# Rounding the first layers of a shared-and-experts stage into three products, with a new order of its steps

## The chip, the cores and the metric

One core of one Trainium2 chip runs the whole kernel. The metric is the device time of one execution in microseconds; each version is timed several times and the median is given. TensorE is called PE here, VectorE DVE, ScalarE ACT, GpSimd POOL, and the queue that loads TensorE's stationary operand PEld.

## What is computed

The input x holds 64 graphs of 128 nodes with 128 features, in fp32. Eight blocks follow each other; each normalises x over its features and adds its result to x. The change is in the sixth, a shared network and four experts:

```python
def _L2_ffn_ref(x, sW1, sb1, sW2, sb2, sW3, sb3, eW1, eb1, eW2, eb2, eW3, eb3, gW, gb):
    h = relu(x @ sW1 + sb1); h = relu(h @ sW2 + sb2); shared = h @ sW3 + sb3
    # four experts: 128 -> 128 -> 64 -> 128
    h = relu(einsum('baf,efh->ebah', x, eW1) + eb1)
    h = relu(einsum('ebah,ehg->ebag', h, eW2) + eb2)
    all_out = einsum('ebag,ego->ebao', h, eW3) + eb3
    gates = softmax(x @ gW + gb)
    topv, topi = top_k(gates, 2)
    return shared + sum of the two chosen experts, weighted by softmax(topv)
...
x = x + _L2_ffn_ref(_layernorm(x), ...)
```

The five first layers (one shared, four experts) all multiply the same normalised x by a 128x128 weight.

## The kernel before

x stays in on-chip memory for the whole kernel. A stage handles four graphs at a time (a group, 4 x 128 = 512 columns); there are 16 groups, in 8 iterations of two (g = 0 and 1), and in each iteration every engine runs a fixed list of steps. This text numbers the groups n = 0 to 15. The stage of this case is number 5 (PH_TWO), after a graph-attention stage (4) and before another (6).

The steps of stage 5 for one group, with the name that the order uses:

- `stats`, `mom` (DVE), `rstd` (POOL, two small instructions), `shift` (DVE), `apply` (ACT, four instructions): the normalisation.
- `xnT` (PE, four transposes into a bank of PSUM that the gate logits use too), `xcp` (ACT) copies the result to the tile `xnt`.
- `lg` (PE): the gate logits, eight short products. `g0` to `g23` (DVE): the choice of two experts, 24 small steps, each waiting for the one before; `ex1` (ACT) stands between `g2` and `g3`, and `ex2` (ACT) between `g17` and `g18`.
- `h1_0` to `h1_4` (PE): the five first layers, one fp32 product of 128x128 by 128x512 each, into two PSUM banks in turn. `r1_0` to `r1_4` (ACT) apply bias and relu, and free the bank.
- `h2_s`, `h2_a`, `h2_b` (PE) and `r2_s`, `r2_a`, `r2_b` (ACT): the second layers.
- `gb0`, `gb1` (PE) spread the gate weights over partitions once `g23` is done; `mul0`, `mul1` (DVE) multiply them in.
- `gT` (PE) and `gtc` (ACT) transpose the gates for the bias product; `out` (PE) is the third layers with the bias; `upd` (DVE) adds to x.

The order on each engine is planned offline: `TWO_PLAN` gives every step a time for group 0, group 1 comes `TWO_EVERY` later, and `run_phases` sorts all steps of an engine by that time, modulo two times `TWO_EVERY`. A step whose time lies beyond the period is done for an earlier group, so the plan also says how deep the groups overlap. Every engine executes its list strictly in that order; a step whose semaphore is not yet there blocks all behind it. The times of the plan have no other effect.

The first `xnT` of a stage waits until the whole stage before has updated x; all steps of other engines for the first group may run ahead.

The last steps of a stage are put out after its loop, merged with the first steps of the next; `before[k]()` puts out one-time work of stage k ahead of these. A stage's loop runs `ITER - parts` times, where `parts` is the number of periods that one iteration's steps span.

In stage 3 the kernel already uses the method of the change: `split_down1`, `split_high` and `split_low` round fp32 values to the format fp32r ("high"), subtract to get the rest ("low"), and line 1355 multiplies three times with fp32r operands (high x high, high x low, low x high).

Of the kernel before, what the change touches and what calls it, by code (L numbers as in the profile page):

```python
# [89 lines left out]
at_ids ssm_conv ssm_tap ssm_sh0 ssm_sh1 ssm_sh2 ssm_dt ssm_dtx ssm_dte ssm_dtl ssm_dts ssm_tri ssm_tanhx  # L90
ssm_tanhb ssm_silux ssm_silub ssm_z ssm_tz ssm_gz ssm_xt ssm_xd ssm_cb ssm_seg ssm_dec ssm_m ssm_y ssm_yg
ssm_sq ssm_yt ssm_ytc ssm_o""".split()

CONSTS = """bf rows folds a score ones count names names_all mask mask_rest fill_zero fill wide_v down1_high
down1_low packed""".split()

# [3 lines left out]
def program(nc, x_in, adj_in, small_in, down1_in, big3_in, out):  # L100
# [8 lines left out]
    with ctx:  # L109
# [354 lines left out]
        def ssm_pe():  # L464
# [40 lines left out]
            def xt0(pe, i, g):  # L505
                pe.wait_ge(sem["ssm_silux"], nth_group(i, g, 1, 1))
# [19 lines left out]
            def cb(pe, i, g):  # L526
                pe.wait_ge(sem["ssm_silub"], nth_group(i, g, 1, 1))
# [189 lines left out]
        def ssm_dve():  # L717
# [67 lines left out]
            def dts(dve, i, g):  # L785
                dve.wait_ge(sem["ssm_dtl"], nth_group(i, g, 1, 1))
# [15 lines left out]
            def silux(dve, i, g):  # L802
                dve.wait_ge(sem["ssm_tanhx"], nth_group(i, g, 1, 1))
                dve_.scalar_tensor_tensor(out=A[g][:, 0:2 * W], in0=Bb[g][:, 0:2 * W], scalar=1.0, in1=A[g][:, 0:2 * W],  # L804
                                          op0=ALU.add, op1=ALU.mult).then_inc(sem["ssm_silux"], 1)

            def silub(dve, i, g):
                dve.wait_ge(sem["ssm_tanhb"], nth_group(i, g, 1, 1))
# [6 lines left out]
                ins.then_inc(sem["ssm_silub"], 1)  # L815

# [1621 lines left out]
        def combine(dve):  # L2438
            for i in range(ITER):
                dve.wait_ge(turn("loaded_y", i % 2), 32 * (i // 2 + 1))  # L2440
                for c in range(2):
# [31 lines left out]
                   "T5.3 D1.2 P0 T5.3 D1.2 P0 T5.3 D1.2 P0 D1.2 P3.0")  # L2473
        TWO_PLAN = ("stats:0.00 mom:1.87 rstd:2.97 shift:4.57 apply:4.89 xnT:6.53 xcp:7.15 lg:7.89 h1_0:8.07 g0:8.51 "
# [374 lines left out]
```

## Time and profile before

| | |
|---|---|
| median of 3 runs | 2572.98 us (2571.04 to 2573.22) |
| the profiled execution, its time | 2577.39 us |
| the profiled execution, its span | 2575.6 us |
| PE busy | 2221.6 us, 86% of the span |
| DVE busy | 1517.7 us, 59% |
| ACT busy | 1254.2 us, 49% |
| POOL busy | 877.9 us, 34% |
| stage 5, from its first `xnT` to that of stage 6 | 1502.48 to 1746.58, 244.1 us |

The profile is of one execution, and the span runs from its first instruction to its last. A matmul of fp32 appears as two records. Matmuls overlap in the pipeline, so their durations add up to more than the time they take; the distance from start to start is what counts. PEclk is the granted clock of TensorE as a share of 2.4 GHz.

### The profile page before, as it was taken

How to read it: one execution, taken by the hardware profiler on the slowest of the kernel's cores; microseconds unless marked ns; L12 is line 12 of the kernel's file. 1: busy time of each engine (PE TensorE's matmuls, PEld its weight loads, DVE VectorE, ACT ScalarE, POOL GpSimd, SP SyncE). 2: the span in 40 equal slices, each digit the busy share in tenths (PEclk: the TensorE clock that was granted, in tenths of full speed). 3: DMA queues.
4: the chain of work that ended last, by engine and by line, in shares of the span. 5: the costliest groups of instructions: out<-in, count | busy, mean ns of one | idle time of the engine just before them, and what ended most of it. 6: DMA issues, size and time to landing. Idle time of an engine off the chain costs nothing.

```text
span 2575.6 us, 50308 instructions
## 1 busy us (share of the span) xinstructions
PE 2221.6 (86%) x15988; PEld 1689.2 (66%) x15988; DVE 1517.7 (59%) x5970; ACT 1254.2 (49%) x3404; POOL 877.9 (34%) x1068
## 2 busy tenths in 40 slices
PE   4889989979997999999998989999788886599990
PEld 3767777756765667766766755557556564488880
DVE  4767877779995334333333744446556664566655
ACT  3856666569993101111110855548477775234430
POOL 1133333311110333232334200002127676566660
PEclk8989999989997989888888999999799997799995
DMA  6191000010000000000001000000000001122217
GB/s 195 66 412 66 0 0 0 4 46 19 18 12 1 1 1 0 0 0 0 0 0 67 2 1 1 0 0 1 1 2 31 30 25 36 57 73 69 71 47 196
DMA packets 57576, 99.81 MB, mean 39 GB/s; under 512 B 6462, under 2 KB 41284, under 8 KB 57088
## 3 DMA queue, kind: packets, MB, share of 16 engines
q1 hardware_dynamic: 45056, 70.62, 7.9%
q0 software_dynamic: 12416, 27.89, 3.5%
q8 instruction: 55, 0.90, 0.1%
q14 instruction: 49, 0.40, 0.1%
HBM read 42.36 MB, written 58.20 MB: 39 GB/s over the span
## 4 chain that ended last, share of the span: by engine, by line
PE 70%; DVE 9%; ACT 9%; issue 4%; DMA 3%; POOL 3%; DVEq 0%; ACTq 0%; SPq 0%; POOLq 0%
PE ps L1355 15%; PE ps L2249 7%; PE ps L2258 4%; PE ps L1328 3%; PE ps L1321 3%; ACT A L1119 2%; PE ps L366 2%; DMA x<-x_dram 2%; PE ps L383 2%; PE ps L368 2%; PE ps L359 1%; DVE xn L292 1%; PE ps L1048 1%; DVE A L804 1%; PE ps L1582 1%
## 5 line engine op out<-in xcount | busy, mean ns | idle before, releaser
L277 POOL TENSOR_TENSOR vare<-moments,small 128x4 f32<-128x4 f32 x112 | 22.6, 202 | 774.8 <-DVE moments L272 774.6
L1433 POOL TENSOR_TENSOR B<-B 128x512 f32<-128x512 f32 (+2 forms) x192 | 158.6, 826 | 320.6 <-DVE B L1387 309.3
L1355 PE MATMUL ps<-big_rounded,A_rounded 128*128 128x512 f32 x512 | 207.9, 406 | 0.0
L2325 POOL DMA_INDIRECT y<-late x160 | 158.4, 990 | 99.0 <-ACT late L2286 60.6
L1387 DVE TENSOR_TENSOR B<-ps,gsm 128x512 f32<-128x512 f32 x128 | 81.7, 685 | 179.0 <-PE ps L1355 179.0
L306 ACT ACTIVATE xn<-x,shift,rstd 128x128 f32 (+1 forms) x320 | 131.2, 483 | 95.2 <-DVE shift L298 95.2
L1119 ACT ACTIVATE A<-A,row 128x128 f32<-128x128 f32 x512 | 160.9, 392 | 15.0 <-DVE row L1177 13.5
L1355 PE MATMUL ps<-big_rounded,odd_and_o_rounded 128*128 128x512 f32 x512 | 165.2, 405 | 0.0
L2249 PE MATMUL ps<-B_rounded 128*114 128x512 f32 (+1 forms) x480 | 158.2, 411 | 3.2 <-DVE B_rounded L2398 1.6
L331 ACT ACTIVATE xnt<-ps 128x512 f32<-128x512 f32 x16 | 9.6, 597 | 303.2 <-PE ps L322 303.2
L2416 DVE TENSOR_TENSOR A<-ps,C 114x512 f32<-114x512 f32 (+1 forms) x120 | 82.6, 688 | 103.1 <-ACT C L2280 103.1
L2280 ACT ACTIVATE C<-ps 114x512 f32<-114x512 f32 (+1 forms) x120 | 71.8, 598 | 104.3 <-PE ps L2249 102.5
L254 DVE BATCH_NORM_STATS2 stats<-x 128x6 f32 (+1 forms) x512 | 110.3, 280 | 13.8 <-DMA x<-x_dram 8.4
L1177 DVE CUSTOM_DVE_ANT_0 A<-ps,C 128x128 f32<-128x128 f32 x512 | 114.4, 285 | 6.1 <-issue 5.9
L2258 PEld LDWEIGHTS ps<-xn,A 114*128 114x128 f32 (+1 forms) x960 | 113.3, 191 | 5.6 <-DVE A L2416 1.9
L1355 PEld LDWEIGHTS ps<-big_rounded,A_rounded 128*128 128x128 f32 x512 | 100.3, 196 | 25.3
L280 POOL TENSOR_TENSOR rstd<-vare,small 128x4 f32<-128x4 f32 x112 | 113.2, 1011 | 8.8
L1355 PEld LDWEIGHTS ps<-big_rounded,odd_and_o_rounded 128*128 128x128 f32 x512 | 99.7, 195 | 24.2
L2258 PE MATMUL ps<-xn,A 114*128 114x128 f32 (+1 forms) x960 | 113.7, 274 | 1.4 <-DVE A L2416 1.4
L1048 PE MATMUL ps<-small,A 128*128 128x128 f32 x512 | 83.5, 287 | 13.0 <-ACT A L1119 7.4
L2249 PE MATMUL ps<-B_rounded,odd_and_o_rounded 128*114 128x512 f32 (+1 forms) x240 | 94.6, 394 | 0.0
L2249 PEld LDWEIGHTS ps<-B_rounded 128*114 128x114 f32 (+1 forms) x480 | 79.9, 178 | 21.9 <-DVE B_rounded L2398 2.0
(463 smaller groups left out, 6105.1 us busy)
## 6 DMA issues: line engine op xcount, KB each, us to landing
rows<-late SPq DMA_DIRECT2D x1, 34056.0 KB, 88.3
A<-y SPq DMA_DIRECT2D x16, 512.0 KB, 6.1
big<-big_dram SPq DMA_DIRECT2D x1, 4264.0 KB, 13.1
C<-adj_dram SPq DMA_DIRECT2D x16, 256.0 KB, 2.8
out_dram<-x SPq DMA_DIRECT2D x8, 512.0 KB, 3.8
small<-small_dram SPq DMA_DIRECT2D x1, 4017.5 KB, 12.7
y<-late POOLq DMA_INDIRECT x160, 2.3
big<-down_dram SPq DMA_DIRECT2D x1, 2048.0 KB, 8.0
```

Of the source, the lines that this page charges most:

```text
L254: ins = dve_.bn_stats(stats[:, g, e, :], xg(i, g, e))
L280: pool_.tensor_tensor(rstd[:, g, :], vare[:, g, :], s("minus_half")[:, 0:GRAPHS], ALU.pow)\
L306: ins = act_.activation(xn[g][:, e, :], xg(i, g, e), ACT.Identity, bias=shift[:, g, e:e + 1], scale=rstd[:, g, e:e + 1])
L1048: ins = pe_.transpose(slot(ring(f"pt{hf}{c}"), j), slot(A[hf], 4 * c + j), s("ident"))
L1119: ins = act_.activation(slot(A[hf], n), slot(A[hf], n), ACT.Exp, bias=row[:, hf, n:n + 1], scale=-1.0)
L1177: ins = dve_.tensor_tensor_reduce(out=slot(A[hf], n), in0=slot(SCORES[j], e * 2 + p), in1=slot(bias1[g], 2 * hf + e), scale=-1.0, scalar=3 ...
L1355: ins = pe_.matmul(PS[g][(2, 0)[e % 2] + b][:, :], h, w[:, j * 2 * W + b * W:j * 2 * W + (b + 1) * W], start=j == 0 and n == 0, stop=j == ...
L1433: pool_.tensor_tensor(t[:, 0:half], t[:, 0:half], t[:, half:2 * half], ALU.add)\
L2249: ins = pe_.matmul(bank[0:m, :], w, f, start=n == 0, stop=n == 2)
L2258: ins = pe_.matmul(slot(y_bank(at[1]), q), hidden(at, c)[0:m, q * N:(q + 1) * N], w2_in[at[1] % 2][0:m, c * C:(c + 1) * C], start=c == 0, ...
L2325: pool.indirect_dma_start(y_dram, bass.IndirectOffsetOnAxis(ap=where, axis=0), y_out[b % 4][:, q * C:(q + 1) * C], None, bounds_check=2 * ...
L2416: dve_.tensor_tensor(hidden(at, c)[0:m, :], UP[c][1][0:m, :], SILU[c][0:m, :], ALU.mult)\
```

## The change

The five first layers no longer multiply in fp32. DVE gets two new steps, `xh` (a copy of `xnt` to fp32r) and `xl` (the rest), and each `h1_` step becomes three fp32r products accumulated in the same bank. `h1_0` and `h1_1` wait for `xl` in place of the copy `xcp`. The weights are split once, by `split_first2` on DVE, put out at the end of stage 4's loop. The tiles used (`odd_and_o`, the second half of `late`) are free in stage 5. All 60 steps have new times in the plan, `TWO_EVERY` is 13.35 in place of 9.39, and an iteration's steps span three periods, not two. Some semaphores of the second stage (ssm) are merged with each other; its instructions and their order stay.

```diff
+        w_high2, w_low2 = (late_r[:, B * C // 2 + n * 5 * N:B * C // 2 + (n + 1) * 5 * N] for n in range(2))
+        xh2 = [odd_and_o_r[:, 2 * g * W:(2 * g + 1) * W] for g in range(NG)]
+        xl2 = [odd_and_o_r[:, (2 * g + 1) * W:(2 * g + 2) * W] for g in range(NG)]
+
+        def split_first2(dve):
+            parts = (("s1", 0, N), ("e1", N, 5 * N))
+            for name, a, b in parts:
+                ins = dve_.tensor_copy(w_high2[:, a:b], s(name))
+            ins.then_inc(sem["const"], 1)
+            dve.wait_ge(sem["const"], const("two_high"))
+            for name, a, b in parts:
+                ins = dve_.tensor_tensor(w_low2[:, a:b], s(name), w_high2[:, a:b].bitcast(F32), ALU.subtract)
+            ins.then_inc(sem["const"], 1)
...
             def h1_1(pe, i, g):
-                pe.wait_ge(sem["xnt_ready"], upto(PH_TWO, i, g))
+                pe.wait_ge(sem["two_xl"], nth_group(i, g, 1, 1))
                 if g or not first(i):
                     pe.wait_ge(sem["two_r1"], nth_group(i, g, 5, 0))
-                pe_.matmul(H1[(g + 1) % 2][:, :], s("e1")[:, 0:128], xnt[g][:, :], start=True, stop=True).then_inc(sem["two_h1"], 1)
+                parts = ((w_high2, xh2[g]), (w_high2, xl2[g]), (w_low2, xh2[g]))
+                for n, (w, moved) in enumerate(parts):
+                    ins = pe_.matmul(H1[(g + 1) % 2][:, :], slot(w, 1), moved, start=n == 0, stop=n == 2)
+                ins.then_inc(sem["two_h1"], 1)
...
+            def xh(dve, i, g):
+                dve.wait_ge(sem["xnt_ready"], upto(PH_TWO, i, g))
+                dve_.tensor_copy(xh2[g], xnt[g][:, :]).then_inc(sem["two_xh"], 1)
+
+            def xl(dve, i, g):
+                dve.wait_ge(sem["two_xh"], nth_group(i, g, 1, 1))
+                dve_.tensor_tensor(xl2[g], xnt[g][:, :], xh2[g].bitcast(F32), ALU.subtract).then_inc(sem["two_xl"], 1)
...
+        TWO_PLAN = ("stats:0.00 mom:0.21 shift:1.40 rstd:1.49 apply:4.17 xnT:5.14 xh:8.46 xl:9.26 xcp:10.37 lg:13.05 "
+                    "h1_0:15.13 g0:16.49 g1:17.25 g2:17.34 ex1:17.63 r1_0:17.89 g3:19.42 g4:19.82 g5:20.00 g6:20.27 "
+                    "g7:20.32 g8:20.57 h1_1:22.25 g9:22.79 g10:23.38 r1_1:23.52 h1_2:23.52 g11:23.55 h2_s:23.82 "
+                    "g12:24.10 g13:24.42 g14:24.50 ex2:24.51 h1_3:24.68 g15:24.97 g16:25.32 g17:25.78 g18:25.99 "
+                    "g19:26.55 h1_4:26.62 g20:26.63 r1_2:26.90 g21:27.02 r1_3:27.40 h2_a:27.65 g22:27.78 g23:27.82 "
+                    "gb0:28.41 r2_s:28.43 h2_b:29.75 r1_4:30.42 r2_a:30.55 gb1:31.10 mul0:31.22 r2_b:32.07 gtc:33.21 "
+                    "mul1:33.68 gT:34.70 out:35.92 upd:42.97 ")
+        TWO_EVERY = 13.35
```

Sorted modulo the period, the new plan gives each engine this list per group (n is the group whose `xnT` opens it):

```
PE    xnT(n) gT(n-2) h1_1(n-1) out(n-2) h1_2(n-1) h2_s(n-1) h1_3(n-1) lg(n) h1_4(n-1) h2_a(n-1) gb0(n-1) h1_0(n) h2_b(n-1) gb1(n-1)
ACT   apply(n) ex1(n-1) r1_0(n-1) r2_b(n-2) gtc(n-2) r1_1(n-1) xcp(n) ex2(n-1) r1_2 r1_3 r2_s r1_4 r2_a(n-1)
DVE   stats(n) mom(n) g21-g23(n-2) shift(n) upd(n-3) g0-g2(n-1) mul0(n-2) g3-g7(n-1) mul1(n-2) g8(n-1) xh(n) xl(n) g9-g20(n-1)
```

Before, PE's list was `xnT(n) h2_b(n-1) lg(n) h1_0(n) h1_1(n) gb0(n-1) gb1(n-1) gT(n-1) h1_2(n) h1_3(n) h2_s(n) h1_4(n) out(n-1) h2_a(n)`.

## Rows read from the trace of the kernel before

**Rows 1.** Windows of stage 5: length, busy PE, PEld, DVE, ACT, POOL, then PEclk.

```profile
1502.48:1529.70 27.22, 26.08 (x119) 14.06 (x119) 11.41 (x67) 13.88 (x29) 2.42 (x4) 0.86 0.00 1
1529.70:1723.14 193.44, 193.44 (x1185) 111.88 (x1183) 90.41 (x481) 98.00 (x208) 15.71 (x26) 1.00 0.00 0
1723.14:1746.58 23.44, 21.95 (x156) 13.76 (x155) 10.11 (x46) 9.40 (x19) 1.21 (x2) 1.00 0.01 1
```

**Rows 2.** Timeline of PE, one period: start, duration, engine, line, tiles, records.

```profile
1633.86 0.66 PE L1491 MATMUL ps<-small,xn 128*128 128x128 f32 x4
...
1635.46 1.06 PE L1497 MATMUL ps<-small,xnt 128*128 128x4 f32 x8
1636.37 1.10 PE L1504 MATMUL ps<-xnt,small 128*128 128x512 f32 x2
...
1638.27 1.09 PE L1554 MATMUL ps<-small,gsm 128*64 128x128 f32 x16
...
1640.28 1.02 PE L1514 MATMUL ps<-xnt,small 128*128 128x512 f32 x2
...
1642.86 1.02 PE L1522 MATMUL ps<-xnt,small 128*128 128x512 f32 x2
1643.81 1.12 PE L1578 MATMUL ps<-small,C 16*128 16x512 f32 x2
...
1647.73 1.08 PE L1535 MATMUL ps<-A,small 128*64 128x512 f32 x4
1648.74 0.66 PE L1491 MATMUL ps<-small,xn 128*128 128x128 f32 x4
```

**Rows 3.** Timeline of PE in stage 3: first and last of 34 fp32r products.

```profile
1134.51 0.39 PE L1355 MATMUL ps<-big_rounded,A_rounded 128*128 128x512 f32 x1
...
1142.19 0.40 PE L1355 MATMUL ps<-big_rounded,A_rounded 128*128 128x512 f32 x1
```

**Rows 4.** Groups of DVE in stage 3 (busy, mean ns of one): splitting into fp32r.

```profile
L1416 DVE TENSOR_TENSOR A_rounded<-A,odd_and_o_rounded 128x512 fp32r<-128x512 f32 x12 | 7.7, 685 | 0.0
L1409 DVE CAST odd_and_o_rounded<-A 128x512 fp32r<-128x512 f32 x12 | 4.5, 421 | 0.0
```

**Rows 5.** Timeline of DVE in stage 4, behind the loop's last steps.

```profile
1485.37 0.18 DVE L438 RECIPROCAL inv<-tot 128x4 f32<-128x4 f32 x1 [0.53 <-ACT A L412]
1487.39 0.29 DVE L426 CUSTOM_DVE_ANT_0 B<-ps,C 128x128 f32<-128x128 f32 x1 [1.85 <-PE ps L383]
```

**Rows 6.** Timeline of DVE in stage 5: `stats`; first and last of eleven gate steps.

```profile
1637.77 0.87 DVE L254 BATCH_NORM_STATS2 stats<-x 128x6 f32 x4 [0.43 <-issue]
...
1641.81 0.17 DVE L1264 TENSOR_TENSOR gsm<-gsm 128x16 f32<-128x16 f32 x1
...
1643.89 0.16 DVE L1456 TENSOR_TENSOR gsm<-gsm 128x4 f32<-128x4 f32 x1
```

**Rows 7.** Timeline of ACT and POOL: a relu, `apply`; the second step of `rstd`.

```profile
1638.67 0.69 ACT L1640 ACTIVATE B<-ps,small 128x512 f32<-128x512 f32 x1
...
1643.72 1.63 ACT L306 ACTIVATE xn<-x,shift,rstd 128x128 f32 x4
...
1508.31 1.01 POOL L280 TENSOR_TENSOR rstd<-vare,small 128x4 f32<-128x4 f32 x1
```

**Rows 8.** Windows around the start of stage 5.

```profile
1499.00:1502.48 3.48, 0.12 (x2) 0.03 (x1) 1.30 (x7) 1.65 (x4) 1.21 (x2) 0.60 0.00 0
1502.48:1509.50 7.02, 6.33 (x16) 3.86 (x17) 1.68 (x12) 1.28 (x2) 1.21 (x2) 0.50 0.00 1
1509.50:1516.00 6.50, 6.05 (x21) 2.21 (x19) 3.01 (x19) 5.54 (x12) 0.00 (x0) 0.96 0.00 0
```

**Rows 9.** Timeline of PE, DVE and PE at the end of stage 5.

```profile
1741.83 1.09 PE L1578 MATMUL ps<-small,C 16*128 16x512 f32 x2 [0.67 <-DVE B L1667]
...
1745.84 0.69 DVE L1671 TENSOR_TENSOR x<-ps,x 128x512 f32<-128x512 f32 x1 [2.29 <-PE ps L1582]
...
1746.58 0.65 PE L351 MATMUL ps<-small,xn 128*128 128x128 f32 x4 [0.78 <-DVE x L1671]
```

More of the change, by code:

```diff
@@ L89 @@
 two_gb two_mul at_var at_root at_shift at_score at_max at_exp at_pt at_ptc at_inv at_raw at_bc at_rstdc
[L90 to L95, printed above, removed]
+at_ids ssm_conv ssm_tap ssm_sh0 ssm_sh1 ssm_sh2 ssm_dt ssm_dtx ssm_dts ssm_tri ssm_z ssm_tz ssm_gz ssm_xt
+ssm_xd ssm_cb ssm_seg ssm_dec ssm_m ssm_y ssm_yg ssm_sq ssm_yt ssm_ytc ssm_o ssm_tanh ssm_silu ssm_dte two_xh
+two_xl""".split()
+CONSTS = """bf rows folds a score ones count names names_all mask mask_rest fill_zero fill wide_v down1_high down1_low
+two_high two_low packed""".split()
 TURNS = """mha_adj gate_step expert_gated expert_y expert_sum at_scat at_idx big_scat loaded_y""".split()
@@ L505, in xt0 @@
             def xt0(pe, i, g):
-                pe.wait_ge(sem["ssm_silux"], nth_group(i, g, 1, 1))
+                pe.wait_ge(sem["ssm_silu"], nth_group(i, g, 2, 1))
                 pe.wait_ge(sem["ssm_gz"], nth_group(i, g, 2, 2))
@@ L526, in cb @@
             def cb(pe, i, g):
-                pe.wait_ge(sem["ssm_silub"], nth_group(i, g, 1, 1))
+                pe.wait_ge(sem["ssm_silu"], nth_group(i, g, 2, 2))
                 if g or not first(i):
@@ L653, in dtl @@
             def dtl(act, i, g):
-                act.wait_ge(sem["ssm_dte"], nth_group(i, g, 1, 1))
-                act_.activation(gsm[g][:, 3, 0:BH], gsm[g][:, 2, 0:BH], ACT.Ln, bias=1.0).then_inc(sem["ssm_dtl"], 1)
+                act.wait_ge(sem["ssm_dte"], nth_group(i, g, 2, 1))
+                act_.activation(gsm[g][:, 3, 0:BH], gsm[g][:, 2, 0:BH], ACT.Ln, bias=1.0).then_inc(sem["ssm_dte"], 1)
             def tanhx(act, i, g):
@@ L661, in tanhx @@
                     act.wait_ge(sem["ssm_o"], nth_group(i, g, 1, -1))
-                act_.activation(Bb[g][:, 0:2 * W], A[g][:, 0:2 * W], ACT.Tanh).then_inc(sem["ssm_tanhx"], 1)
+                act_.activation(Bb[g][:, 0:2 * W], A[g][:, 0:2 * W], ACT.Tanh).then_inc(sem["ssm_tanh"], 1)
             def tanhb(act, i, g):
                 act.wait_ge(sem["ssm_sh2"], nth_group(i, g, 3, 3))
-                act_.activation(Bb[g][:, 2 * W:3 * W], A[g][:, 2 * W:3 * W], ACT.Tanh).then_inc(sem["ssm_tanhb"], 1)
+                act_.activation(Bb[g][:, 2 * W:3 * W], A[g][:, 2 * W:3 * W], ACT.Tanh).then_inc(sem["ssm_tanh"], 1)
             def tz0(act, i, g):
@@ L681, in dec0 @@
                 act.wait_ge(sem["ssm_seg"], nth_group(i, g, 4, 1))
-                act.wait_ge(sem["ssm_silux"], nth_group(i, g, 1, 1))
+                act.wait_ge(sem["ssm_silu"], nth_group(i, g, 2, 1))
                 act_.activation(Bb[g][:, 0 * W:1 * W], SSM_SEG[:, :], ACT.Exp).then_inc(sem["ssm_dec"], 1)
@@ L785, in dts @@
             def dts(dve, i, g):
-                dve.wait_ge(sem["ssm_dtl"], nth_group(i, g, 1, 1))
+                dve.wait_ge(sem["ssm_dte"], nth_group(i, g, 2, 2))
                 if not first(i):
@@ L802, in silux @@
             def silux(dve, i, g):
-                dve.wait_ge(sem["ssm_tanhx"], nth_group(i, g, 1, 1))
+                dve.wait_ge(sem["ssm_tanh"], nth_group(i, g, 2, 1))
                 dve_.scalar_tensor_tensor(out=A[g][:, 0:2 * W], in0=Bb[g][:, 0:2 * W], scalar=1.0, in1=A[g][:, 0:2 * W],
-                                          op0=ALU.add, op1=ALU.mult).then_inc(sem["ssm_silux"], 1)
+                                          op0=ALU.add, op1=ALU.mult).then_inc(sem["ssm_silu"], 1)
             def silub(dve, i, g):
-                dve.wait_ge(sem["ssm_tanhb"], nth_group(i, g, 1, 1))
+                dve.wait_ge(sem["ssm_tanh"], nth_group(i, g, 2, 2))
                 if not first(i):
@@ L814, in silub @@
                                                     in1=A[g][r, 2 * W:3 * W], op0=ALU.add, op1=ALU.mult)
-                ins.then_inc(sem["ssm_silub"], 1)
+                ins.then_inc(sem["ssm_silu"], 1)
             def gz0(dve, i, g):
@@ L1477, in slot4 @@
             return t[:, q * W:(q + 1) * W]
+        late_r = rounded("late", [128, B * C])
+        w_high2, w_low2 = (late_r[:, B * C // 2 + n * 5 * N:B * C // 2 + (n + 1) * 5 * N] for n in range(2))
[10 more added lines that the diff above has]
+            ins.then_inc(sem["const"], 1)
         def pair(g, p):
@@ L1500, in h1_0 @@
             def h1_0(pe, i, g):
-                pe.wait_ge(sem["xnt_ready"], upto(PH_TWO, i, g))
+                if first(i) and g == 0:
+                    pe.wait_ge(sem["const"], const("two_low"))
+                pe.wait_ge(sem["two_xl"], nth_group(i, g, 1, 1))
                 if g or not first(i):
                     pe.wait_ge(sem["two_r1"], nth_group(i, g, 5, -1))
-                pe_.matmul(H1[(g + 0) % 2][:, :], s("s1"), xnt[g][:, :], start=True, stop=True).then_inc(sem["two_h1"], 1)
+                parts = ((w_high2, xh2[g]), (w_high2, xl2[g]), (w_low2, xh2[g]))
@@ L1506, in h1_1 @@
+                for n, (w, moved) in enumerate(parts):
+                    ins = pe_.matmul(H1[(g + 0) % 2][:, :], slot(w, 0), moved, start=n == 0, stop=n == 2)
+                ins.then_inc(sem["two_h1"], 1)
             def h1_1(pe, i, g):
-                pe.wait_ge(sem["xnt_ready"], upto(PH_TWO, i, g))
+                pe.wait_ge(sem["two_xl"], nth_group(i, g, 1, 1))
                 if g or not first(i):
                     pe.wait_ge(sem["two_r1"], nth_group(i, g, 5, 0))
-                pe_.matmul(H1[(g + 1) % 2][:, :], s("e1")[:, 0:128], xnt[g][:, :], start=True, stop=True).then_inc(sem["two_h1"], 1)
+                parts = ((w_high2, xh2[g]), (w_high2, xl2[g]), (w_low2, xh2[g]))
@@ L1512, in h1_2 @@
+                for n, (w, moved) in enumerate(parts):
+                    ins = pe_.matmul(H1[(g + 1) % 2][:, :], slot(w, 1), moved, start=n == 0, stop=n == 2)
+                ins.then_inc(sem["two_h1"], 1)
             def h1_2(pe, i, g):
                 pe.wait_ge(sem["two_r1"], nth_group(i, g, 5, 1))
-                pe_.matmul(H1[(g + 2) % 2][:, :], s("e1")[:, 128:256], xnt[g][:, :], start=True, stop=True).then_inc(sem["two_h1"], 1)
+                parts = ((w_high2, xh2[g]), (w_high2, xl2[g]), (w_low2, xh2[g]))
@@ L1516, in h1_3 @@
+                for n, (w, moved) in enumerate(parts):
+                    ins = pe_.matmul(H1[(g + 2) % 2][:, :], slot(w, 2), moved, start=n == 0, stop=n == 2)
+                ins.then_inc(sem["two_h1"], 1)
             def h1_3(pe, i, g):
                 pe.wait_ge(sem["two_r1"], nth_group(i, g, 5, 2))
-                pe_.matmul(H1[(g + 3) % 2][:, :], s("e1")[:, 256:384], xnt[g][:, :], start=True, stop=True).then_inc(sem["two_h1"], 1)
+                parts = ((w_high2, xh2[g]), (w_high2, xl2[g]), (w_low2, xh2[g]))
@@ L1520, in h1_4 @@
+                for n, (w, moved) in enumerate(parts):
+                    ins = pe_.matmul(H1[(g + 3) % 2][:, :], slot(w, 3), moved, start=n == 0, stop=n == 2)
+                ins.then_inc(sem["two_h1"], 1)
             def h1_4(pe, i, g):
                 pe.wait_ge(sem["two_r1"], nth_group(i, g, 5, 3))
-                pe_.matmul(H1[(g + 4) % 2][:, :], s("e1")[:, 384:512], xnt[g][:, :], start=True, stop=True).then_inc(sem["two_h1"], 1)
+                parts = ((w_high2, xh2[g]), (w_high2, xl2[g]), (w_low2, xh2[g]))
@@ L1524, in h2_s @@
+                for n, (w, moved) in enumerate(parts):
+                    ins = pe_.matmul(H1[(g + 4) % 2][:, :], slot(w, 4), moved, start=n == 0, stop=n == 2)
+                ins.then_inc(sem["two_h1"], 1)
             def h2_s(pe, i, g):
@@ L1672, in upd @@
                     .then_inc(sem["x_new"], 1)
-            return {"mul0": mul0, "mul1": mul1, "upd": upd, "stats": lambda d, i, g: ln_stats(d, PH_TWO, i, g),
-                    "mom": lambda d, i, g: ln_moments(d, PH_TWO, i, g), "shift": lambda d, i, g: ln_shift(d,
-                    PH_TWO, i, g), **{f"g{n}": step for n, step in enumerate(gate_chain(ONE_N, two_ops))}}
+            return {"xh": xh, "xl": xl, "mul0": mul0, "mul1": mul1, "upd": upd, "stats": lambda d, i,
+                    g: ln_stats(d, PH_TWO, i, g), "mom": lambda d, i, g: ln_moments(d, PH_TWO, i, g),
+                    "shift": lambda d, i, g: ln_shift(d, PH_TWO, i, g), **{f"g{n}": step for n,
+                    step in enumerate(gate_chain(ONE_N, two_ops))}}
         def two_pool():
@@ L2473, in program @@
                    "T5.3 D1.2 P0 T5.3 D1.2 P0 T5.3 D1.2 P0 D1.2 P3.0")
-        TWO_PLAN = ("stats:0.00 mom:1.87 rstd:2.97 shift:4.57 apply:4.89 xnT:6.53 xcp:7.15 lg:7.89 h1_0:8.07 g0:8.51 "
[6 rows of a table removed]
-        TWO_EVERY = 9.39
+        TWO_PLAN = ("stats:0.00 mom:0.21 shift:1.40 rstd:1.49 apply:4.17 xnT:5.14 xh:8.46 xl:9.26 xcp:10.37 lg:13.05 "
[6 rows of a table added]
+        TWO_EVERY = 13.35
         AT_PLAN = ("stats:0.00 mom:2.80 pw:3.83 w:4.53 apply:6.06 sr:6.75 xnT:7.79 r0:8.11 xcp:9.51 rm0:12.34 "
```

4 lines of the change are left out of this document (2 added, 2 removed), and 6 rows, old and new, of the table TWO_PLAN.

## The prediction, made before the change was run

> **What bounds the kernel now.** I read the page first: PE is busy for 86% of the span and carries 70% of the chain that ended last. Then I cut stage 5 into windows, from its first `xnT` to the first `xnT` of stage 6, because both wait for all of the stage before and so nothing of PE's work crosses them. They are 244.10 us apart [rows 1]: 27.22 for the first two groups, 193.44 for thirteen more, 23.44 from the last `xnT` to the next stage. In the long middle PE is busy for all of it at the full clock, while DVE has 90 and ACT 98 of 193 us. So the middle is PE's own issue time and nothing else: a period per group of 193.44 / 13 = 14.88 us, which the timeline shows again (1633.86 to 1648.74 [rows 2]). DVE and ACT matter there only if a step of theirs comes late. In the first 27 and the last 23 us it is the other way round: there latencies count too.
>
> **The products.** An fp32 product of 512 columns takes 0.86 us, start to start: three follow each other (`h1_2`, `h1_3`, `h2_s`) from 1640.28 to 1642.86 [rows 2]. Their recorded durations (1.02) overlap and are not the price. An fp32r product of the same shape has its row in stage 3: 33 intervals between 1134.51 and 1142.19, 7.68 / 33 = 0.233 us, at the full clock nearly throughout [rows 3]. Three make 0.70. So each of five first layers saves 0.16 us, and a group 0.79. The gain is that small because three products take the place of what costs 3.7 of them.
>
> The Trainium skill ("FP8 and Floating Point Precision", the part on precision) describes true fp32 as four passes of high and low parts through the array. Its page "TensorE: Matmul & The Clock Gate" (Wait — 56ns, not 53.3ns?) gives a warm product of 512 columns 215.7 ns; by that the five layers would save 5 x (0.86 - 0.65) = 1.05 us a group. The trace has 0.233 for this very form, and the sum goes by the row.
>
> **What the order does to PE.** The period before holds small overheads where one kind of step meets another: `h1_0` and `h1_1` take 1.90 together (1636.37 to 1638.27 [rows 2]) and not 1.72, `h1_4` before `out` 0.95. Steps on 64 of the array's columns beside full ones show them too: `xnT` with `h2_b` behind it takes 1.60. The new list has about as many such seams, one more by my count (`gb0`, `h1_0`, `h2_b` alternate between kinds); I add 0.06. New period: 14.88 - 0.79 + 0.06 = 14.15 us, if PE never waits. Bounds: 14.0 if seams go away, 14.35 if each mixed pair costs another 0.1.
>
> **Does PE wait in the middle?** I walk one period, `xnT(n)` at 0, each step by its row. PE: `gT` 0.6, `h1_1` 0.7, `out` 1.5, `h1_2` 5.4, `h2_s` 6.1, `h1_3` 7.0, `lg` 7.7, `h1_4` 8.6, `h2_a` 9.5, `gb0` 10.5, `h1_0` 11.4, `h2_b` 12.2, `gb1` 13.2, next `xnT` 14.15. ACT: `r1_1` from 1.6, then `xcp` to 2.9 (a step of 512 columns is 0.6 to 0.69 us [rows 7]). DVE: `xh` 0.42 and `xl` 0.69 [rows 4], to 4.0; this is where the change adds a wait, because `g9` to `g20` of the group before are queued behind `xh`, which waits for `xcp`. A gate step takes 0.21 us (ten intervals in 2.08 [rows 6]), so `g17` is done at 5.9, `ex2` at 6.1, and `r1_2`, queued behind `ex2` on ACT, at 6.8; `h1_4` needs it at 8.6. `g20` 6.8, `stats` and `mom` (0.87 and some 0.5 [rows 6]) 8.1, `g23` 8.7; `gb0` needs it at 10.5. `rstd` on POOL takes 1.3 (its second step 1.01 [rows 7]), so `shift` 9.6, `upd` 10.3, `g0` to `g2` 11.0. ACT does `r2_a` to 11.2 and `apply` (1.63 [rows 7]) to 12.8; the next `xnT` needs it at 14.15. `mul0` goes to 12.2, `ex1` to 12.9, `g7` to 14.0, `mul1` (behind `gb1`) to 15.0; `gtc` (behind `gT`) to 15.4; `out` needs both at 15.65. The least slack is that of `gtc`, 0.3 us; all others have 0.6 or more. DVE's load grows from about 7 to 8.1 us of 14.15. So the middle stays PE's: 13 x 14.15 = 183.95, against 193.44.
>
> **The start.** It is deeper now, and DVE puts `stats(1)` behind `xh(0)` and `xl(0)`, and `g0(0)` behind `shift(1)`. The clock granted is half at the start, because PE had idled (0.50 for 7 us from 1502.48, then 0.96 [rows 8]). From `xnT(0)`: copy done 1.75, `lg` to 3.5, `h1_0(0)` (0.43 each at half clock) to 4.8. DVE meanwhile: `xl` 2.9, `stats` and `mom` 4.3, `rstd` 5.6, then `apply(1)` to 7.5, so PE idles 2.8 us before `xnT(1)`, where before it was never idle that long. `h1_1`, `h1_2`, `h2_s`, `h1_3` take it to about 13.5, partly at half clock, `lg(1)` to 14.4. `g17(0)` stands behind `xl(1)` and is done at 14.2; so `ex2`, `r1_2`, and `h1_4(0)` at 15.2, a wait of nearly 1 us. Then `h2_a` to 17.0, a short wait for `g23(0)` (17.1), and `gb0`, `h1_0(1)`, `h2_b`, `gb1` to 20.8. I take 21.3 for `xnT(2)`, against 27.22: less work was done ahead of it, and it comes back at the end. If the clock is still half to the end of this stretch, 25.2.
>
> **The end.** From `xnT(15)`: the full list once, 14.15; then `gT`, `h1_1` 0.92; `out` 3.92 [rows 2]; `h1_2`, `h2_s`, `h1_3`, `h1_4` 0.70 + 0.86 + 0.70 + 0.80; `h2_a` 1.01; `gb0`, `gb1`, `gT` 2.01 [rows 2]; `h2_b` 1.01; a wait for `mul1` 0.75; the last `out` to its `upd` 4.01 and on to stage 6 0.74 [rows 9]. Sum 31.6, against 23.44: the last group now lies a whole `out` and five layers behind.
>
> **The split of the weights.** Two casts and two subtractions of 128 and 512 columns: 0.42 + 0.69 [rows 4], and 0.1 to 0.2 for each short one, some 1.4 us. They stand ahead of the step at 1485.37 [rows 5], in idle time of 0.53 us, with 1.85 us more before 1487.39, where DVE waits for PE. I cost them at nothing; with that cover gone, 1.4. The merged semaphores of stage 2 count the same steps in the same order: nothing.
>
> **Sum.** 21.3 + 183.95 + 31.6 = 236.85, against 244.10: 7.25 us less. The profiled execution took 2577.39 us (span 2575.6 and 1.8 around it), so it would take 2570.1. The median of the runs is 4.4 below that execution; the gain is the same number of steps, so 2572.98 - 7.25 = 2565.7, say 2566.
>
> **Rivals.**
> 1. *The clock takes the gain back.* Stage 5 starts at half clock, and the new start has an idle stretch in it and short `lg` products around it. For it: 0.50 lasted 7 us even with dense products [rows 8]. Against: once up, it stayed at 1.00 for 194 us [rows 1]. Price 4 us, and with the weights' split in the open 1.4 more: 2570 to 2572, no change that can be told.
>    The Trainium skill ("TensorE: Matmul & The Clock Gate", Part 1) says the array is throttled by default and activity releases it; the rows agree, with 0.50 after idling.
> 2. *The seams shrink.* The new order packs better than I count, period 13.9: 13 x 0.25 + 1 = 4 us more, 2561.
> 3. *DVE's new wait reaches PE (slower).* `xh` waits for `xcp` with half of the gate chain behind it. If `xcp` came late by more than the slack, `ex2`, `r1_2`, `h1_4` and `gb0` would all slip, every period. `gtc` could do it too, at 0.3. A wait of 0.5 us per period eats the gain (7.25 / 14), one of 0.9 makes 2578. For it: the walk has many links and each adds a semaphore's latency of under 0.1. Against: 1.7 us of slack on the chain through `xh`.
>
> **How the numbers follow.** A measurement of this kernel tells 0.2%, 5.1 us, from no change. My case, a gain of 5.2 to 9: 0.48. Rival 2, more: 0.12. Rival 1 and halfway cases: 0.27. Rival 3 and the like: 0.13. So faster 0.60, same 0.27, slower 0.13. The range takes in rival 2's 2561, less one for the bound of 14.0, and the lower part of rival 3: 2560 to 2576. My own case alone is 2563 to 2568.
>
> **What would show it.** An `h1_` step of three records 0.233 apart; a period of 14.1 to 14.2 with PE busy throughout; DVE's `xh` right behind `xcp`; a start of 21 and an end of 32 us. It is wrong if PE shows idle time ended by `gtc`, `r1_2` or the gate chain in the middle, if fp32r products beside fp32 ones are more than 0.233 apart, or if the window of the middle shows a clock below 1.00.

## The result, and the profile after

The changed kernel takes 2557.42 us (median of 4 runs, 2551.46 to 2558.0) where the kernel before takes 2572.88 (4 runs, 2571.04 to 2573.22). The ratio is 0.9935, with a 95% interval of 0.9924 to 0.9947: 15.5 us less by the medians. Forecast was 2566 and a range of 2560 to 2576. The direction was right; the gain is twice what was forecast, and lies outside the range.

The profiled execution took 2551.46 us, the fastest of the four, so the two profiles are 25.9 us apart where the medians are 15.5 apart. How much of that belongs to the change has to be read stage by stage. First the three windows of stage 5, as in [rows 1] (length, busy PE, PEld, DVE, ACT, POOL, PEclk):

```profile
1493.90:1514.03 20.13, 15.77 (x85) 10.82 (x85) 10.55 (x57) 10.06 (x22) 2.44 (x4) 0.75 0.00 1
1514.03:1693.95 179.92, 179.92 (x1251) 124.69 (x1249) 108.58 (x508) 100.99 (x209) 15.96 (x26) 1.00 0.00 0
1693.95:1724.91 30.96, 29.50 (x206) 20.48 (x204) 14.45 (x61) 13.31 (x26) 1.21 (x2) 1.00 0.00 1
```

| stage 5, us | before | forecast | after |
|---|---|---|---|
| start, to the third `xnT` | 27.22 | 21.3 | 20.13 |
| period of the middle | 14.88 | 14.15 | 13.84 |
| thirteen periods | 193.44 | 183.95 | 179.92 |
| end, from the last `xnT` | 23.44 | 31.6 | 30.96 |
| all | 244.10 | 236.85 | 231.01 |

Stage 5 is 13.1 us shorter. PE is still busy for every microsecond of the middle, at the full clock.

One period on PE, the answer to [rows 2] (the columns are those of the timeline; line 1567 is `h2_a`, 1586 `gb0`, 1523 `h1_0`, 1575 `h2_b`, 1597 `gb1`, 1506 `xnT`, 1532 `h1_1`, 1610 the start of `out`, 1539 `h1_2`, 1512 `lg`, 1553 `h1_4`):

```profile
1564.72 1.08 PE L1567 MATMUL ps<-A,small 128*64 128x512 f32 x4
1565.63 1.04 PE L1586 MATMUL ps<-small,gsm 128*64 128x128 f32 x16
1566.61 0.97 PE L1523 MATMUL ps<-odd_and_o_rounded,late_rounded 128*128 128x512 f32 x3
1567.50 0.64 PE L1575 MATMUL ps<-A,small 128*64 128x512 f32 x1
...
1568.41 1.04 PE L1597 MATMUL ps<-small,gsm 128*64 128x128 f32 x16
1569.39 0.66 PE L1506 MATMUL ps<-small,xn 128*128 128x128 f32 x4
...
1569.91 0.95 PE L1532 MATMUL ps<-odd_and_o_rounded,late_rounded 128*128 128x512 f32 x3
1570.79 1.12 PE L1610 MATMUL ps<-small,C 16*128 16x512 f32 x2
...
1574.54 0.94 PE L1539 MATMUL ps<-odd_and_o_rounded,late_rounded 128*128 128x512 f32 x3
...
1576.88 0.95 PE L1512 MATMUL ps<-small,xnt 128*128 128x4 f32 x8
1577.69 0.95 PE L1553 MATMUL ps<-odd_and_o_rounded,late_rounded 128*128 128x512 f32 x3
1578.56 1.08 PE L1567 MATMUL ps<-A,small 128*64 128x512 f32 x4
```

From `h2_a` to the next step is 0.91 us, and 1.01 in [rows 2] (1647.73 to 1648.74). It is the same instruction on the same operands; what stands behind it has changed, `gb0` in place of `xnT`. `out` takes 3.75 us up to `h1_2`, and 3.92 up to `h2_a` in [rows 2]. Of these 0.17, e2 below gives 0.09 to the order; the other 0.08 comes with the fp32r product behind it and is part of what the products save.

DVE in the same period:

```profile
1572.18 0.43 DVE L1693 CAST odd_and_o_rounded<-xnt 128x512 fp32r<-128x512 f32 x1 [1.81 <-ACT xnt L1626]
1572.64 0.69 DVE L1697 TENSOR_TENSOR odd_and_o_rounded<-xnt,odd_and_o_rounded 128x512 fp32r<-128x512 f32 x1
...
1574.89 0.16 DVE L1456 TENSOR_TENSOR gsm<-gsm 128x4 f32<-128x4 f32 x1
1575.33 0.17 DVE L1459 TENSOR_SCALAR gsm<-gsm 128x4 f32<-128x4 f32 x1 [0.27 <-ACT gsm L1680]
...
1577.59 0.18 DVE L1466 TENSOR_TENSOR gsm<-gsm 128x16 f32<-128x16 f32 x1
```

With `xnT` at 1569.39, the walk of the prediction can be laid beside it: `xl` ends at 3.9 (4.0 forecast), `g17` at 5.7 (5.9), `g23` at 8.4 (8.7).

### The profile page after: what moved, and what is told of

It reads as the page before. It is cut to its first block, busy times and chain, and to the rows that moved or that the text cites. A ratio compares the mean times of both kernels' runs of the same rounds, so it can differ in the third digit from the quotient of the medians.

```text
span 2549.7 us, 50405 instructions
## 1 busy us (share of the span) xinstructions
PE 2188.4 (86%) x16044; PEld 1693.6 (66%) x16068; DVE 1539.3 (60%) x6006; ACT 1257.2 (49%) x3404; POOL 877.9 (34%) x1068
## 4 chain that ended last, share of the span: by engine, by line
PE 69%; DVE 10%; ACT 9%; issue 5%; POOL 3%; DMA 3%; DVEq 0%; ACTq 0%; SPq 0%; POOLq 0%
PE ps L1355 15%; PE ps L2290 7%; PE ps L2299 4%; PE ps L1328 3%; PE ps L1321 3%; PE ps L366 2%; ACT A L1119 2%; PE ps L383 2%; DMA x<-x_dram 2%; PE ps L368 2%; PE ps L359 1%; DVE xn L292 1%; PE ps L1048 1%; DVE A L804 1%; PE ps L1614 1%
## 5 line engine op out<-in xcount | busy, mean ns | idle before, releaser
L254 DVE BATCH_NORM_STATS2 stats<-x 128x6 f32 (+1 forms) x512 | 110.0, 278 | 13.9 <-DMA x<-x_dram 8.6
## 6 DMA issues: line engine op xcount, KB each, us to landing
big<-big_dram SPq DMA_DIRECT2D x1, 4264.0 KB, 13.1
```

The lines of the kernel that those rows point to most:

```text
L254: ins = dve_.bn_stats(stats[:, g, e, :], xg(i, g, e))
```

## Where the rest of the difference is

The same work outside stage 5 takes different times in different executions of one kernel. I took the times at which PE first reaches each stage from the twelve profiles of the experiments below as well (stage 1 is the ssm stage, 2 the attention of eight heads). Stage 1 and 2 together show two values. Here is stage 2 in the kernel of before, in its first profile and in a second one (`e9`), as windows with the same columns:

```profile
525.41:810.92 285.51, 255.03 (x3136) 184.92 (x3137) 244.78 (x1579) 247.78 (x688) 41.58 (x50) 0.94 0.06 18
```
```profile
524.97:807.20 282.23, 252.21 (x3137) 182.48 (x3137) 244.79 (x1580) 248.16 (x688) 41.58 (x50) 0.95 0.06 19
```

| profile | stage 1 | stage 2 | stage 3 | stage 5 | span |
|---|---|---|---|---|---|
| before | 392.3 | 285.5 | 597.8 | 244.1 | 2575.6 |
| before again (e9) | 391.0 | 282.2 | 594.5 | 244.5 | 2570.0 |
| after | 391.0 | 282.4 | 593.7 | 231.0 | 2549.7 |
| after again (e8) | 391.0 | 282.4 | 596.5 | 231.3 | 2554.2 |
| order only (e2) | 392.2 | 285.5 | 592.8 | 240.0 | 2564.4 |
| two casts more (e11) | 392.2 | 285.5 | 594.5 | 234.2 | 2562.2 |

So some 8 us of what the two first profiles show ahead of stage 5 is between executions. Stage 5 alone is a sound measure: in its steady part it agrees to 0.01 us in each of the two pairs of one kernel, and as a whole to 0.3 and 0.4 us (the difference lies in its start).

## The experiments

The times of e1 to e8 are medians beside the kernel before on the same chip; a period is the time between the third and the sixteenth `xnT` divided by 13. e9 to e12 were timed once each (2571.77, 2575.03, 2564.00 and 2560.58 us, beside one run of the kernel before at 2568.14). One run tells little here: e9 is that same kernel and lies 3.6 us above it. So these four are read by their profiles, stage by stage.

**e1 and e2: the two halves of the change.** e1 has the products in the old order:

```diff
-        TWO_PLAN = (the new plan)
+        TWO_PLAN = (the old plan, with "xh:8.40 xl:8.45" between g21:8.32 and g0:8.51)
```

> The three fp32r products with xh and xl, but every other step in the order of before (xh and xl stand between g21 and g0 on DVE). If the products alone carry the gain: the period of the middle falls from 14.88 by 5 x 0.16 to 14.1 us, start and end shorten likewise, stage 5 takes 16 x 0.79 = 12.6 us less (231.5), the kernel 12 to 13 us less. If the new order carries part of the gain (fewer losses where kinds of steps meet), this kernel gains clearly less than the changed one, or loses time on PE waiting for xl in front of h1_0, which here comes 0.9 us after the copy.

2562.1 us against 2571.9 (ratio 0.9964, 0.9950 to 0.9977). Stage 5 is 233.47, the period 14.235. PE behind `lg`, and DVE there:

```profile
1606.95 1.05 PE L1512 MATMUL ps<-small,xnt 128*128 128x4 f32 x8
1608.04 0.96 PE L1523 MATMUL ps<-odd_and_o_rounded,late_rounded 128*128 128x512 f32 x3
```
```profile
1606.75 0.43 DVE L1693 CAST odd_and_o_rounded<-xnt 128x512 fp32r<-128x512 f32 x1 [0.79 <-ACT xnt L1626]
1607.22 0.69 DVE L1697 TENSOR_TENSOR odd_and_o_rounded<-xnt,odd_and_o_rounded 128x512 fp32r<-128x512 f32 x1
```

`h1_0` comes 1.09 us behind `lg`, not 0.91 as in [rows 2]: it waits for `xl`, which ends at 1607.91. The products themselves save 14.88 - 14.235 = 0.645 here, with a wait of up to 0.18 in it (1.09 less 0.91).

e2 has the new order and nothing else:

```diff
         TWO_PLAN = (the new plan, without xh and xl)
         pe_.matmul(H1[(g + 0) % 2][:, :], s("s1"), xnt[g][:, :], start=True, stop=True)
```

> The new order with fp32 products, without xh and xl. If the new order makes the meetings of steps cheaper by 0.25 us a period (13.84 was measured for the changed kernel, 14.09 is the arithmetic of the products alone): period 14.6, thirteen periods 3.3 us less, start shorter by 5, end longer by 8, in sum no change to 2 us better or worse than before. If the order's better meetings depend on the short fp32r products: period 14.88 or more, and the kernel 2 to 4 us slower than before.

2564.27 us (ratio 0.9969, 0.9959 to 0.9979). Its windows:

```profile
1497.64:1515.02 17.38, 16.69 (x78) 9.60 (x78) 7.91 (x49) 10.53 (x22) 2.44 (x4) 0.76 0.00 1
1515.02:1705.26 190.24, 190.24 (x1186) 112.61 (x1184) 96.27 (x481) 101.75 (x208) 15.96 (x26) 1.00 0.00 0
1705.26:1737.64 32.38, 30.92 (x198) 18.82 (x196) 13.52 (x59) 13.42 (x26) 1.21 (x2) 1.00 0.01 1
```

The period is 190.24 / 13 = 14.634: with the same products, PE's list takes 0.246 us less when its steps stand in another order, with PE busy all the time in both. Start and end, 49.76, are 0.9 less than before's 50.66. So the order is worth 4.1 us in stage 5 by itself. My sum had it cost 13 x 0.06 = 0.8 in the middle.

Where the 0.246 come from can be read step by step. These are the distances from the start of a step to the start of the next one, each the mean of ten periods; all other steps differ by less than 0.01:

| step | before: us, next step | e2: us, next step | difference |
|---|---|---|---|
| `xnT` | 0.586, `h2_b` | 0.493, `gT` | -0.093 |
| `h2_b` | 1.010, `lg` | 0.909, `gb1` | -0.101 |
| `h2_a` | 1.010, `xnT` | 0.909, `gb0` | -0.101 |
| `out` | 3.925, `h2_a` | 3.833, `h1_2` | -0.092 |
| `lg` | 0.915, `h1_0` | 0.810, `h1_4` | -0.105 |
| `h1_0` | 0.942, `h1_1` | 1.056, `h2_b` | +0.114 |
| `h1_4` | 0.952, `out` | 1.035, `h2_a` | +0.083 |
| `gb0` | 0.923, `gb1` | 0.973, `h1_0` | +0.050 |

```profile
1610.79 0.95 PE L1497 MATMUL ps<-small,xnt 128*128 128x4 f32 x8
1611.60 1.10 PE L1522 MATMUL ps<-xnt,small 128*128 128x512 f32 x2
1612.63 1.08 PE L1535 MATMUL ps<-A,small 128*64 128x512 f32 x4
1613.54 1.04 PE L1554 MATMUL ps<-small,gsm 128*64 128x128 f32 x16
1614.52 1.12 PE L1504 MATMUL ps<-xnt,small 128*128 128x512 f32 x2
```

(The lines are `lg`, `h1_4`, `h2_a`, `gb0` and `h1_0` in e2.) The steps on 64 columns are `h2_a`, `h2_b`, `gb0` and `gb1`. A full-width step takes some 0.09 more when one of these stands behind it, and one of these takes 0.10 more when a full-width step stands behind it. `lg` and `h1_0` also take 0.10 more right behind a 64-column step (`h1_0` by the changed kernel and e5), and `h1_0` and `h1_4` take 0.08 more right behind `lg`. Before, the list has three runs of 64-column steps (`h2_b`; `gb0 gb1`; `h2_a`), and so six places where the width changes; the new order has two runs (`h2_a gb0`; `h2_b gb1`) and four such places. (`gT`, on 16 columns, is left out of this count: it takes 0.11 in both orders, and `gb1` takes 0.97 whether `gT` or `xnT` stands behind it.) One run less is what the order brings. The profile shows this price and which neighbours go with it, and not what the array does there.

From e2 to the changed kernel the products come in, with `xh` and `xl` (and the merged semaphores, worth nothing by e3 below), and the period falls from 14.634 to 13.840, by 0.794, which is the 0.79 of the prediction. e1's 0.645 lies 0.149 below it, within the wait that e1 shows, so in the middle the two halves add up. At the ends they do not: the products shorten start and end by 2.2 us in the old order (50.66 to 48.42 in e1) and lengthen them by 1.3 in the new one (49.76 to 51.09), where the start is 2.75 us longer with `xh` and `xl` in it. In all of stage 5 the order alone takes 4.1 us off, the products alone 10.6, both together 13.1.

**e3: the merged semaphores alone**, all of the diff's lines on `ssm_` names and nothing else.

> The kernel of before with nothing but the semaphores of the second stage merged as in the change. If they cost and bring nothing: the time of before within 2 us. If part of the gain outside stage 5 is theirs: 2 to 8 us less.

2572.78 us (11 runs) against 2571.9: ratio 1.0003 (0.9994 to 1.0012), stage 5 at 244.09. They are worth nothing.

**e4 and e5: what makes a place between two steps dear.** e4 moves `h1_0` on PE, so that the four 64-column steps form one run:

```diff
-        h1_4:.. h2_a:.. gb0:.. h1_0:15.13 h2_b:.. gb1:..
+        h1_4:.. h1_0:13.30 h2_a:.. gb0:.. h2_b:.. gb1:..
```

> The changed kernel with h1_0 moved ahead of h2_a on PE, so that h2_a, gb0, h2_b, gb1, all on 64 columns of the array, follow each other. If a meeting of a 64-column step with a full one costs 0.1 to 0.17 us and one among 64-column steps 0.06: period 13.84 less 0.15 to 0.2, the kernel about 2 to 3 us less than the changed one. If the losses have to do with the semaphores of each step and not with its shape: no change against the changed kernel.

2557.9 us (ratio 0.9947, 0.9934 to 0.9961); period 13.90, not shorter. The expectation was wrong for the sum and right for the part. PE in one period of e4:

```profile
1599.66 0.95 PE L1532 MATMUL ps<-odd_and_o_rounded,late_rounded 128*128 128x512 f32 x3
1600.90 1.12 PE L1610 MATMUL ps<-small,C 16*128 16x512 f32 x2 [0.29 <-DVE B L1707]
...
1609.40 1.08 PE L1567 MATMUL ps<-A,small 128*64 128x512 f32 x4
1610.31 1.04 PE L1586 MATMUL ps<-small,gsm 128*64 128x128 f32 x16
1611.18 0.59 PE L1575 MATMUL ps<-A,small 128*64 128x512 f32 x1
```

`gb0` to `h2_b` (line 1586 to 1575) takes 0.87 us; in the changed kernel `gb0` to `h1_0` takes 0.98 and `h1_0` to `h2_b` 0.89 for 0.70 of products. But now `out` (line 1610) comes 1.24 us behind `h1_1`, not 0.88: it waits for `mul1`. The chain behind it starts on ACT, where `r2_a` waits for the later `h2_a`, and `apply` (1.63 us) is queued behind `r2_a`, then `ex1`, `r1_0` and `r2_b`, which `mul1` needs. That led to e5, which differs from e4 in one step on ACT:

```diff
-        r1_4 r2_a:30.55 apply:4.17
+        r1_4 apply:3.80 r2_a:30.55
```

> The kernel of e4 (h1_0 ahead of h2_a on PE) with apply put ahead of r2_a on ACT. In e4 the 64-column steps met cheaply as expected, but out waited 0.36 us per period for mul1, because apply stood behind the later r2_a and pushed r2_b back. If that is all of it, the wait goes and the period is 13.90 - 0.36 = 13.54 us, stage 5 some 227 us, the kernel about 4 us less than the changed one. If another step takes over the wait, the period stays at 13.8 to 13.9.

2555.12 us (ratio 0.9933, 0.9919 to 0.9946); stage 5 at 226.95, against 231.32 in e8. The thirteen periods take 176.34, 13.565 on average, and that mean hides two values: the first is 14.41, with a wait of 0.86 for `mul1`, and the other twelve are 13.49, without any wait of PE. So grouping the four steps is worth 13.84 - 13.49 = 0.35 us a period once the stage is settled. PE in e5:

```profile
1606.36 0.94 PE L1553 MATMUL ps<-odd_and_o_rounded,late_rounded 128*128 128x512 f32 x3
1607.14 0.86 PE L1523 MATMUL ps<-odd_and_o_rounded,late_rounded 128*128 128x512 f32 x3
1607.93 1.08 PE L1567 MATMUL ps<-A,small 128*64 128x512 f32 x4
1608.84 1.04 PE L1586 MATMUL ps<-small,gsm 128*64 128x128 f32 x16
...
1610.57 1.04 PE L1597 MATMUL ps<-small,gsm 128*64 128x128 f32 x16
```

`h1_4` takes 0.78 here and 0.87 in the changed kernel, `h1_0` 0.79 and 0.89, `gb0` 0.87 and 0.98, `h2_b` 0.86 (1609.71 to 1610.57) and 0.91. The number of steps and of semaphores is the same, so the losses go with the neighbours' width and not with the semaphores of each step. The gain shows in stage 5; the median is only 0.9 below e8's, within what executions differ.

**e6 and e7: the start.** In the changed kernel PE idles ahead of the second `xnT`:

```profile
1497.10 1.63 PE L1523 MATMUL ps<-odd_and_o_rounded,late_rounded 128*128 128x512 f32 x3
1501.00 1.12 PE L1506 MATMUL ps<-small,xn 128*128 128x128 f32 x4 [2.28 <-ACT xn L306]
```

e6 gives all steps but `stats` and `mom` five microseconds more in the plan, which puts these two ahead of `xh`:

```diff
-        stats:0.00 mom:0.21 .. xh:8.46 xl:9.26
+        stats:0.05 mom:0.10 .. xh:13.46 xl:14.26
```

> The changed kernel with stats and mom of the next group put ahead of xh and xl on DVE. Theory: PE idles 2.3 us ahead of the second xnT at the start of stage 5 only because stats(1) waits behind xl(0); ahead of it, apply(1) comes 2 us or more earlier, the start shortens by 1.5 to 2.3 us and the middle stays at 13.84. Rival: the start is set by the half clock and the gate chain (g17 behind xl(1)), so the wait ahead of xnT(1) only moves to h1_4(0): no change.

2552.63 us (ratio 0.9924, 0.9911 to 0.9938). Stage 5 is 230.19, 1.1 less than e8's, and stage 4 is some 1 us shorter too (92.85; 93.8 in e8), since `shift(0)` no longer waits for `rstd` there. Less than the 2.3 us of idle time came back: a part moved to later steps of the start, as the rival said (PE waits 1.95 us ahead of the first group's `h1_4`, and 1.40 in e8).

> e5 and e6 together: period 13.54, start shorter by up to 2 us, stage 5 some 225 us, the kernel about 6 us less than the changed one (some 2551).

2550.15 us (ratio 0.9909, 0.9894 to 0.9924). It is the fastest version here, 5.8 us under the changed kernel beside it. Stage 5 is 224.99, 6.3 less than e8's: start 18.97, thirteen periods 175.40 (13.49 each, e5's settled value from the first on), end 30.62.

> The changed kernel itself once more, beside the others: stage 5 at 231.0 as before, the median at 2557 within 2 us. What lies outside stage 5 is the same work as in the kernel of before; if its time differs from the first profile, that difference is between executions and not the change's.

2555.97 us against 2572.29 (ratio 0.9938, 0.9924 to 0.9951), stage 5 at 231.32.

> The kernel of before once more, for a second profile of it. Every kernel with the merged semaphores showed stage 1 at 391.0 and stage 2 at 282.4 us so far, the two without them 392.2 and 285.5. If the merging does it: 392.2 and 285.5 again. If it is a difference between executions: other values, 391.0 and 282.4 among them. Stage 5 at 244.1 either way.

Stage 1 at 391.0, stage 2 at 282.2: the other values, without the merged semaphores. And e11 below showed 392.2 and 285.5 with them. So it is a difference between executions.

**e10: the price of a product.** Each of the five layers gets a fourth one:

```diff
-                parts = ((w_high2, xh2[g]), (w_high2, xl2[g]), (w_low2, xh2[g]))
+                parts = ((w_high2, xh2[g]), (w_high2, xl2[g]), (w_low2, xh2[g]), (w_low2, xl2[g]))
```

> The changed kernel with a fourth fp32r product (low x low) in each first layer. If PE's issue time is all that the middle of stage 5 is made of and a product costs 0.233 us there as in stage 3: period 13.84 + 5 x 0.233 = 15.0 us. If PE has hidden waits in the period: less is added. If products beside fp32 steps cost more than 0.233: more.

Period 194.92 / 13 = 14.994, which is 1.154 more, 0.231 for a product. The unit price of the prediction (0.233 [rows 3]) holds beside fp32 steps. Stage 5 took 249.21, more than before the change: with four products the rounding would lose.

**e11 and e12: how tight the new wait is.** Casts whose results nobody reads, ahead of `xh`, two a group in e11 (shown) and five in e12:

```diff
+                for m in range(2):
+                    dve_.tensor_copy(late_r[:, B * C // 2 + 10 * N + m * W:B * C // 2 + 10 * N + (m + 1) * W], xnt[g][:, :])
                 dve_.tensor_copy(xh2[g], xnt[g][:, :]).then_inc(sem["two_xh"], 1)
```

> The changed kernel with two more casts of the same size on DVE ahead of xh (their results are not used). They hold up xh, xl and g9 to g23 by 0.75 to 0.85 us. With 1.7 us of slack before gb0 and about 1.4 before h1_4, the period stays at 13.84. Rival: the wait that the change adds is already tight, and the period grows by most of the 0.8.

Period 13.840, unchanged; only the start grew, to 23.3 from 20.4 in e8.

> The same with five casts, 1.9 to 2.1 us. The slack is used up: the period grows by 0.2 to 0.6 us and PE shows idle time ahead of h1_4 or gb0. If the slack is larger than read, 13.84 still; if there is none, 13.84 + 2.

Period 14.139, 0.30 more. PE now waits for `g23` (line 1466) ahead of `gb0`:

```profile
1600.15 1.09 PE L1586 MATMUL ps<-small,gsm 128*64 128x128 f32 x16 [0.19 <-DVE gsm L1466]
```

DVE in the next period:

```profile
1606.75 1.77 DVE L1694 CAST late_rounded<-xnt 128x512 fp32r<-128x512 f32 x5 [1.73 <-ACT xnt L1626]
1608.43 0.42 DVE L1695 CAST odd_and_o_rounded<-xnt 128x512 fp32r<-128x512 f32 x1
```

The five casts hold `xh` up by 1.68 us (0.68 for the two of e11). The period grows over the first groups and then alternates between 14.00 and 14.48, 0.40 above 13.84 on average. So the slack of the chain through `xh` lies between 0.68 and 1.68 us, and 1.68 less 0.40 gives an estimate of 1.3. The 1.7 of the prediction was too much by some 0.4. The start grew to 26.3.

## Why the prediction was wrong, point by point

1. **What bounds the stage: right.** PE's issue time is the whole of the middle, before and after; DVE's new wait never reached it (e11).
2. **The products: right.** 0.79 us a group in the middle (e2 to the changed kernel). In e1 0.15 of it goes into the wait for `xl`.
3. **"The new list has about as many such seams, one more by my count; I add 0.06": this step failed.** The order saved 0.246 us a period (e2). The difference of 0.31 makes 13 x 0.31 = 4.0 us. The count was wrong for the seams that matter: between full width and 64 columns the old list has six, the new one four. And I gave each seam an average, without asking what a step costs by its two neighbours. The rows for that were there: `h2_a` followed by `xnT` took 1.01 us in [rows 2], while its four records, two at a time, are 0.86 us of products. So 0.15 belonged to the neighbours. (The runs agree: `h2_b`, of the same form, takes 0.86 in e5 between two 64-column steps, and 0.10 of the 0.15 goes with the full-width step behind.) e5 bears it out: one run of 64-column steps less, two seams less, 0.35 us less a settled period.
4. **The start: right in kind, 1.2 us too long** (21.3 against 20.13, and 20.43 in e8). The idle time ahead of `xnT(1)` was there (2.28 of 2.8), and the wait for `ex2` at `h1_4(0)` too (1.40, where nearly 1 was forecast). The clock was half for the first stretch and full from about 1504, 10 us in.
5. **The end: right, 0.6 us too long** (31.6 against 30.96).
6. **The weights' split: right.** Its four instructions take 1476.17 to 1477.57, 1.40 us, and DVE still waits 1.07 us for PE right behind them:

```profile
1476.17 0.55 DVE L1487 CAST late_rounded<-small 128x128 fp32r<-128x128 f32 x2
1476.76 0.89 DVE L1491 TENSOR_TENSOR late_rounded<-small,late_rounded 128x128 fp32r<-128x128 f32 x2
1477.57 0.17 DVE L438 RECIPROCAL inv<-tot 128x4 f32<-128x4 f32 x1
1478.81 0.28 DVE L426 CUSTOM_DVE_ANT_0 B<-ps,C 128x128 f32<-128x128 f32 x1 [1.07 <-PE ps L383]
```

7. **The rivals.** The second, "the seams shrink", was the true one, at a chance of 0.12. It was also too small: period 13.9 was its price and 13.84 came, and it had 1 us beside the middle where start and end together were 1.8 shorter. The third did not happen (PE never idles in the middle), and e11 and e12 show how far off it was for the chain through `xh`, some 1.3 us. How far off it was for `gtc` was not tested. The first did not happen: the middle ran at 1.00 and the start came out shorter than forecast.

Summed up: of the 5.8 us by which stage 5 beat the forecast, 4.0 are the order in the middle, 1.2 the start, 0.6 the end. Stage 5 alone would have made 2572.88 - 13.1 = 2559.8, at the very edge of the range. Of the 15.5 us by the medians (13.6 to 19.6 by the interval), 13.1 are placed in stage 5. The other 2.4 are not placed. The same kind of gap stands between medians and stage 5 in e8 (16.3 and 12.8) and e2 (7.6 and 4.1), and none in e5 (17.2 and 17.2). One candidate: from the first `xnT` of stage 7 to the first products of stage 8 (line 2249 of the kernel before) takes 372.8 and 372.7 us in the two profiles of the changed kernel, 373.1 in e6's and 372.8 in e12's, and 375.2 to 377.7 in the other ten (before 376.6, e9 377.1, e1 377.4, e2 375.2, e7 377.7). e4 and e5, with the same stage 7 as the changed kernel, have 376.9 both. Whether the change makes the low value likelier stays open.

## What to carry to other kernels

Where an engine is busy without a gap, its order can still have a price, as here: compare the start-to-start distance of one and the same step with different neighbours, in the rows, before giving each seam an average. Count the runs of steps that use part of TensorE's columns, and make them fewer by grouping. Then look for the wait that the move creates on the engines that fed the old order (e4), since one step moved there gave it back (e5). And look at the single periods before using their mean: e5's 13.565 and e12's 14.139 both hide a settled value. When profiles of a few executions differ by more than the gain, compare the stage that was changed and leave the span alone.

## What the runs showed that was not expected

- A step of 64 columns costs 0.10 us more when a full-width step stands behind it than when one of 64 columns does (1.01 and 0.91 for the same four products), and the profile shows PE busy in both cases. A whole run of such steps between full-width ones cost 0.25 us a period before (e2 has one less) and 0.35 in the changed kernel (e5 has one less).
- Identical work differs by whole steps between executions. Stage 2 takes 282.1 to 282.6 us in eleven of the fourteen profiles and 285.5 in three (before, e2, e11); stage 1 takes 390.8 to 391.1 and 392.2 to 392.3 in the same ones. The way from stage 7 to stage 8 takes 372.7 to 373.1 in four and 375.2 to 377.7 in ten.
